# Routing the second half of the last experts inside their own stage, and GpSimd sending eight tiles' outputs ahead of the second half's rows

## What was changed

The routing of the second half leaves the stage before and is done in the first steps of the experts' own stage: VectorE draws two routing operations ahead of each part of a step, four in a step, ScalarE does the exponential in its step -2 and TensorE the counts in its step 0. VectorE's and ScalarE's steps from 32 on are straight code (before: from 40 on), VectorE's first 16 as well, and the three engines wait for the second half's experts ahead of them. GpSimd stores the outputs of tiles 0 to 7, waits for the routing, and then scatters the second half's rows. The kind with two experts per token (`top2`) keeps its order apart from where the loops are split.

```diff
--- before.py
+++ after.py
@@ -789,7 +789,7 @@
             sem(n) for n in ("exp_asked", "exp_ready", "selected", "counted", "counts_read"))
         self.routed, self.chain = sem("routed"), sem("chain")
         self.scattered, self.stored = scattered, stored
-        self.gated, self.relabelled = sem("gated"), sem("relabelled")
+        self.gated, self.relabelled, self.experts_known = sem("gated"), sem("relabelled"), sem("experts_known")
         self.links = [0]
         ctx.callback(mk.zero)
 
@@ -941,7 +941,8 @@
                 self.ends[now][0:1, :].unsqueeze(1).to_broadcast([1, T // 2, E_N]), ALU.is_ge))
         yield from link(red(self.expert_f[:, 0, :], self.passed[:, :, :], AX, ALU.add))
         yield from link(ts(self.expert_f[:, 1, :], self.expert_f[:, 0, :], float(E_N - 1), None, ALU.min))
-        yield from link(dve.tensor_copy(self.expert_of[:, h * (T // 2):(h + 1) * (T // 2)], self.expert_f[:, 1, :]))
+        dve.tensor_copy(self.expert_of[:, h * (T // 2):(h + 1) * (T // 2)], self.expert_f[:, 1, :]).then_inc(self.experts_known, 1)
+        yield
         if self.top2:
             dve.wait_ge(self.exp_ready, h + 1)
             yield from link(ts(small["z"][:, :], small["e2"][:, :], 1.0, None, ALU.add))
@@ -956,6 +957,7 @@
     MID = kind.ALL // 2
     START = MID + (36 if top2 else 8)
     ROOTS, APART = (START - 17, 13) if top2 else (START + 5, 8)
+    EARLY = 0 if top2 else 8
     w_up, w_down, b_up, b_down, expert_of, x_all, gate = f.w_up, f.w_down, f.b_up, f.b_down, f.expert_of, f.x_all, f.gate
 
     def experts_from(engine, ahead):
@@ -1002,6 +1004,7 @@
         shift = sb("shift", [P, 4, 4])
         out = sb("out", [P, 4, 4, D])
         xt_ps, up_ps, y_ps = ([ps(f"{n}{i}", [P, 512]) for i in range(2)] for n in ("xt", "up", "y"))
+        counts = ps("counts", [P, 512])
         loaded = [sem(f"x_loaded{i}") for i in range(2)]
         fetched = [sem(f"fetched{i}") for i in range(4)]
         out_stored = [sem(f"out_stored{i}") for i in range(4)]
@@ -1083,9 +1086,11 @@
             pool.iota(spare[:, :], pattern=[[P, kind.ALL]], base=0, channel_multiplier=1, allow_small_or_imprecise_dtypes=True).then_inc(numbered, 1)
             pool.wait_ge(numbered, 1)
             pool.tensor_scalar(spare[:, :], spare[:, :], float(K * B * S + 1), None, ALU.add).then_inc(numbered, 1)
-            for n in range(K * HALF):
-                f.scatter(pool, xs, 1, n)
             for t in range(kind.ALL):
+                if t == EARLY:
+                    pool.wait_ge(f.routed, 2)
+                    for n in range(K * HALF):
+                        f.scatter(pool, xs, 1, n)
                 pool.wait_ge(y_copied, t + 1)
                 pool.indirect_dma_start(ys, bass.IndirectOffsetOnAxis(ap=ids[:, t:t + 1], axis=0), y_all[:, t, :], None)\
                     .then_inc(stored[t // MID], 16)
@@ -1129,7 +1134,9 @@
                         mm = nc.tensor.matmul(y_ps[t.slot(2)][:, 0:D], h[:, t.slot(4), c, :], w_down[:, bass.ds(e_now, 1), c, :],
                                               start=(c == 0), stop=(c == FC - 1))
                     mm.then_inc(down_ready, 1)
-            skewed(pe, step, 3, 0, kind)
+                if not top2 and i.static and i.c == 0:
+                    f.count_tokens(pe, counts, 1)
+            skewed(pe, step, 3, 0, kind, pause=(MID, lambda: pe.wait_ge(f.experts_known, 2)))
 
         @block.scalar
         def _(act):
@@ -1155,6 +1162,8 @@
                         act.wait_ge(up_ready, t.count(less=2))
                     act.copy(xt[:, t.slot(2), :], xt_ps[t.slot(2)][:, 0:P]).then_inc(x_copied, 1)
                     act.copy(w_now[:, t.slot(2), :], w_up[:, bass.ds(e_ahead, 1), :].rearrange("p a n -> p (a n)")).then_inc(w_taken, 1)
+                if not top2 and i.static and i.c == -2:
+                    f.exponentials(act, 1)
                 t = i + 2
                 if t.exists():
                     if top2:
@@ -1171,7 +1180,7 @@
                     u, part = (i.c - START) // 8 - 1, (i.c - START) % 8
                     if u < 4 and part >= 4:
                         norm(2 * u + (part - 4) // 2, (0, 1) if part % 2 == 0 else (2, 3))
-            half_way(act, step, 3, 0, kind, MID)
+            half_way(act, step, 3, 0, kind, MID - 8, lambda: act.wait_ge(f.experts_known, 2))
             for u in range(4):
                 if START + 12 + 8 * u >= kind.ALL:
                     norm(2 * u, range(4))
@@ -1227,8 +1236,19 @@
                 dve.scalar_tensor_tensor(out=shift[:, s4, :], in0=mv[:, s4, :, 0], scalar=-1.0, in1=rstd[:, s4, :], op0=ALU.mult, op1=ALU.mult)\
                     .then_inc(shift_ready, 1)
 
+            routing = [f.select(dve, 1)]
+
+            def pull(n, i):
+                for _ in range(n if not top2 and i.static and i.c < 16 else 0):
+                    next(routing[-1], None)
+
             def step(i):
                 e_now, e_ahead = (None, None) if top2 else look(i)
+                if not top2 and i.static and i.c == 3:
+                    pull(64, i)
+                    f.keep_counts(dve, counts, 1)
+                    routing.append(f.place(dve, 1))
+                pull(2, i)
                 t = i + 2
                 if t.exists():
                     s2 = t.slot(2)
@@ -1279,7 +1300,7 @@
                         shifts(2 * u - 2)
                         shifts(2 * u - 1)
             dve.wait_ge(numbered, 2)
-            half_way(dve, step, 3, 0, kind, MID)
+            half_way(dve, step, 3, 0, kind, MID - 8, lambda: dve.wait_ge(f.experts_known, 2), peeled=16)
             if START + 32 + 3 >= kind.ALL:
                 shifts(N_G // 2 - 2)
                 shifts(N_G // 2 - 1)
@@ -1926,7 +1947,6 @@
                     f.count_tokens(pe, counts, 0)
 
             half_way(pe, step, 6, 3, Eights, middle)
-            f.count_tokens(pe, counts, 1)
 
         @block.scalar
         def _(act):
@@ -1981,7 +2001,6 @@
                 if i.static and i.c == begin:
                     f.exponentials(act, 0)
             half_way(act, step, 6, 3, Eights, middle)
-            f.exponentials(act, 1)
 
         @block.vector
         def _(dve):
@@ -2065,7 +2084,6 @@
 
             half_way(dve, step, 6, 1, Eights, middle)
             pull(64)
-            f.route(dve, counts, 1)
 
 
 def build(nc, a, out):
```

## The program it belongs to

```python
def _L1_ffn_ref(x, Wr, br, W1, b1, W2, b2):
    H, E, DFF = (128, 8, 512)
    xt = x.reshape(-1, Hd)
    logits = xt @ Wr + br
    probs = jax.nn.softmax(logits, axis=-1)
    gate = jnp.max(probs, axis=-1)
    idx = jnp.argmax(probs, axis=-1)
    h1 = jnp.maximum(jnp.einsum('th,ehf->etf', xt, W1) + b1[:, None, :], 0.0)
    ye = jnp.einsum('etf,efh->eth', h1, W2) + b2[:, None, :]
    onehot = jax.nn.one_hot(idx, n_exp, dtype=xt.dtype)
    y = jnp.einsum('te,eth->th', onehot, ye) * gate[:, None]
    return y.reshape(B, S, Hd)
...
x = _layernorm(x + _L1_ffn_ref(x, ...), axis=-1)
```

## The kernel as it stood

| | us |
|---|---|
| median of 3 runs | 1900.91 |
| lowest, highest | 1900.08, 1901.46 |
| the profiled execution | 1905.57 |
| its span | 1903.8 |
| TensorE matmul busy in the span | 1327.2 (70%) |
| VectorE busy | 1314.4 (69%) |
| ScalarE busy | 1105.8 (58%) |
| GpSimd busy | 1033.9 (54%) |

### Profiler output for the unedited kernel

The page is one execution under the profiler, slowest core; times in us unless marked ns, Lnnn a source line. Parts: engine busy times, 40 slices in busy tenths (PEclk is TensorE's granted clock), DMA queues, the critical chain, the costliest instruction groups (busy, mean ns, idle before and its releaser), DMA issues. The chain is left out here.

```text
span 1903.8 us, 59793 instructions
## 1 busy us (share of the span) xinstructions
PE 1327.2 (70%) x18195; PEld 1072.9 (56%) x18196; DVE 1314.4 (69%) x4812; ACT 1105.8 (58%) x3183; POOL 1033.9 (54%) x1500
## 2 busy tenths in 40 slices
PE   7999995988888856999740999700002887849990
PEld 5767763666666636999730677400001665639990
DVE  5999995677788764445625666488986677755574
ACT  4777773677767744777632555454444565636674
POOL 2777775233326775777772344225542453867663
PEclk9999997899989977999975999855555998979995
DMA  2444442311112222333535245400000421323344
GB/s 75 106 116 107 112 115 78 108 51 50 50 42 68 80 64 72 90 96 96 156 99 159 62 94 107 78 1 1 1 1 17 162 67 51 91 65 86 89 115 118
DMA packets 201594, 151.98 MB, mean 80 GB/s; under 512 B 20587, under 2 KB 188907, under 8 KB 201067
## 3 DMA queue, kind: packets, MB, share of 16 engines
q1 hardware_dynamic: 188130, 122.73, 24.8%
q0 software_dynamic: 13312, 27.49, 4.4%
HBM read 76.14 MB, written 65.14 MB: 74 GB/s over the span
## 5 line engine op out<-in xcount | busy, mean ns | idle before, releaser
L1120 PE MATMUL ffn_run_up_ps<-ffn_run_xt,ffn_run_w_now 128*128 128x128 f32 x1792 | 247.5, 282 | 25.8 <-ACT ffn_run_w_now L1157 12.3
L1090 POOL DMA_INDIRECT expert_outputs<-ffn_run_y_all,ffn_run_ids x224 | 217.8, 972 | 86.9 <-issue 48.1
L1120 PEld LDWEIGHTS ffn_run_up_ps<-ffn_run_xt,ffn_run_w_now 128*128 128x128 f32 x1792 | 223.1, 196 | 37.9 <-ACT ffn_run_xt L1156 27.1
L838 POOL DMA_INDIRECT tokens_by_expert<-ffn_x_all,ffn_dest x192 | 190.7, 993 | 53.3 <-issue 48.7
L392 POOL TENSOR_TENSOR cross_k_ex<-cross_kt,k_pack 128x256 f32<-128x256 f32 x128 | 76.4, 618 | 193.9 <-ACT cross_kt L591 193.6
L1129 PE MATMUL ffn_run_y_ps<-ffn_weights,ffn_run_h 128*128 x1216 | 173.2, 276 | 0.9 <-DVE ffn_run_y_all L1265 0.5
L1609 POOL TENSOR_TENSOR recur_parts<-ffn_weights,recur_cv 128x62 f32<-128x62 f32 (+30 forms) x62 | 93.4, 1507 | 140.0 <-DVE recur_cv L1688 140.0
L1855 PE MATMUL mixer_m_ps<-mixer_mine,mem_state_coef 128*64 128x64 f32 x4 | 0.5, 334 | 240.4 <-DVE mixer_off_in L1992 240.4
L1129 PEld LDWEIGHTS ffn_run_y_ps<-ffn_weights,ffn_run_h 128*128 128x128 f32 x1216 | 154.5, 193 | 1.3 <-issue 1.3
L1157 ACT COPY ffn_run_w_now<-ffn_weights 128x512 f32 x224 | 139.4, 623 | 0.1
L1855 PEld LDWEIGHTS mixer_m_ps<-mixer_mine,mem_state_coef 128*64 128x64 f32 x4 | 0.3, 204 | 240.5 <-DVE mixer_ones L1990 240.5
(11 more groups left out here) (330 smaller groups left out, 4562.9 us busy)
## 6 DMA issues: line engine op xcount, KB each, us to landing
ffn_run_x<-tokens_by_expert SPq DMA_DIRECT2D x56, 260.0 KB
tokens_by_expert<-fill_zeros SPq DMA_DIRECT2D x32, 292.5 KB, 2.8
ffn_run_yg<-expert_outputs SPq DMA_DIRECT2D x16, 512.0 KB, 4.3
memory_rows<-products_row SPq DMA_DIRECT2D x15, 390.0 KB, 10.1
ffn_weights<-memory_rows SPq DMA_DIRECT2D x15, 390.0 KB
tokens_by_expert<-fill_zeros SPq DMA_DIRECT2D x32, 162.5 KB, 2.6
ffn_weights<-in_pack_ffn SPq DMA_DIRECT2D x1, 4112.0 KB, 14.6
self_turned<-in_x_turned SPq DMA_DIRECT2D x64, 64.0 KB, 1.8
```

The lines of the kernel that those rows point to most:

```text
L838: pool.indirect_dma_start(xs[h], bass.IndirectOffsetOnAxis(ap=self.dest[:, r, t:t + 1], axis=0), self.x_all[:, t, :], None)\
L1090: pool.indirect_dma_start(ys, bass.IndirectOffsetOnAxis(ap=ids[:, t:t + 1], axis=0), y_all[:, t, :], None)\
L1120: mm = nc.tensor.matmul(up_ps[t.slot(2)][:, c * P:(c + 1) * P], w_now[:, t.slot(2), c * P:(c + 1) * P], xt[:, t.slot(2), :], start=True, s ...
```

## Measured

Slower: a run takes 0.58% more time than it did.

The changed kernel takes 1915.66 us (median of 4 runs, 1914.62 to 1918.32), the kernel before 1901.18 us (4 runs, 1900.08 to 1904.28). The two medians differ by 14.5 us. The ratio, 1.0058 with a 95% interval of 1.0035 to 1.008, says less, 11 us (7 to 15): it is what 1915.66 gives beside 1904.66 us, the median of 31 further runs of the kernel before. Slower it is by either. The changed kernel's profiled execution took 1914.62 us with a span of 1912.8 us.

The account below looks back on a forecast made before the run. GpSimd's DMA queue was taken to delay group 0's fetch and stop VectorE and TensorE: +10 us, with the 4 and 1.2 us inside it, and perhaps 1 us back from straight code. 1901 + 9 = 1910 us, between 1902 and 1916.

Parts of the forecast that it names:

- Taking the routing out of the gap frees 1.2 us, not 15: Handoff to the last stage: GpSimd's last row scatter ends at 1687.5 us, VectorE's routing at 1688.6, so only 1.2 us freed.
- The routing in the steps costs about 4 us, partly hidden: Last stage's first steps: VectorE waits for ScalarE's exponential, then needs 2.5 to 3 us a tile against 2.0; 4 us lost.
- From tile 7's output on, 32 scatters and 32 outputs at 1.26 us each make 81 us, and GpSimd has no slack: GpSimd's queue in the last stage: 64 issues from 1722 us take 81 us, so tile 39's output goes out at 1803.
- The first addition comes at 1810 us instead of 1800, +10 us: After tile 48: group 0's data arrives at 1810 us; VectorE waits in order and TensorE stands still, +10 us.
- Nothing after it gains: Rest of the last stage, after the wait for group 0's data: no time is won back there.
- Straight code may give back 1 us: The extra eight steps written as straight code in the last stage: may give back 1 us.

## Review

### Why the prediction was right, and where its steps missed

The prediction said 1910 us, between 1902 and 1916, and slower with a chance of 0.80; the time is 1915.66 us. Direction and main mechanism were right, and the size was helped by luck, as said below: the main cause of the slower time is GpSimd's order, which makes group 0's fetch late, and VectorE's in-order wait for it, which stops TensorE. With 8 scatters less in that queue the last stage of the changed kernel took 215.4 instead of 224.9 us, 9.5 of the 13.8 us that the change added to it; in the kernel before the same 8 scatters were worth at most 0.7 us. With the new order put alone into the kernel before, the stage grew by 7.4 us and the kernel by 0.38%. Point by point:

- **"Taking the routing out of the gap frees 1.2 us, not 15."** That it frees almost nothing was right, but the 1.2 us did not come either. In both kernels the next stage's first load starts 6.2 to 6.4 us after GpSimd's last row scatter does. The routing that ended 1.2 us after that scatter was hidden. The step that failed is counting the handoff from VectorE's end.
- **"The routing in the steps costs about 4 us, partly hidden."** It was mis-sized. Tile 7's output comes 31.5 us after the first load instead of 25.1 us, so 6.4 us, and nothing of it was hidden by then: 3.3 us are there at tile 0, because four of the seven routing operations ahead of tile 0's bias need an exponential that ScalarE does only after its copies and a table load, 1.28 + 0.42 us; the rest is lost in steps 3 to 7, where tiles come 1.7 to 3.6 us apart instead of 1.9. The forecast overlooked TensorE's clock: after 2.7 us without a matmul it was granted 0.50 again from 13 to 15 us after the first load, where the kernel before had 1.00, and tile 0's eight output matmuls took 1.91 us instead of 1.06, some 0.9 of the 3.3 us. With the wait for the fetch taken out by 8 scatters less, the kernel was still 0.22% slower than before: that is the routing's share, less what the steps behind it give back.
- **"From tile 7's output on, 32 scatters and 32 outputs at 1.26 us each make 81 us, and GpSimd has no slack."** Right: 64 issues at 1.274 us took 81.5 us. With only the order changed, the first addition came 112.39 us after the first load, as the sum of tile 7's time, the 64 issues, 2.3 and 3 us gives it; before it was 107.54 us. The Trainium skill, in "DMA: Bandwidth & Descriptors", section "Anatomy of one DMA — SWDGE (gpsimd) path", gives such a DMA a fixed cost of about 2.0 us, most of it the confirmation from the target memory. The trace agrees: SyncE's fetch, which waits for tile 39's output, starts 2.28 us after that output's issue; how much of it is the confirmation, no trace here shows.
- **"The first addition comes at 1810 us instead of 1800, +10 us."** From the first load it came at 118.9 us instead of 107.5, +11.4 us. Two errors of opposite sign nearly cancelled, by luck: tile 39's output went out 3.3 us later than forecast, chiefly since the routing cost more than assumed, and the data followed its fetch by 3.0 us and not 5. The forecast also took the fetch to follow close on tile 39's output before, at 1785 and 1794.5 us; in truth 8 us of slack lay between them, behind a token load of SyncE, and of the 15.7 us by which the order alone delays that output 4.9 us reached VectorE.
- **"Nothing after it gains", and nothing was charged after it either.** This is the term that the sum lacked. After 5.8 us without a matmul, TensorE ran at a granted clock of 0.50 to 0.54 from 1809 to 1815 us, and the stretch from tile 48 to tile 79 grew by 8.8 us although VectorE's first addition was only 6.5 us late behind tile 48: 2.3 us more, for the lower clock and the refilling of the pipeline, which these runs do not separate. Where the clock was 0.50, 8 matmuls of the first layer took 2.05 us instead of 1.06, and two tiles came 3.46 and 3.08 us apart instead of 1.85 and 1.87. With the order alone the stretch grew by 7.4 us for a wait of 4.8. The Trainium skill states the same two levels in "TensorE: Matmul & The Clock Gate", in the section on the HAM clock gate: 1.2 GHz after an idle stretch, 2.4 GHz once busy again. The trace agrees with its 0.50 and 1.00.
- **"Straight code may give back 1 us."** In the trace of a kernel with only that layout the stage was 1.0 us shorter; the time could not resolve it. In the changed kernel 1.6 us came back between tiles 7 and 48, 0.9 us of it unexplained.

The sum of the stage is 6.4 - 1.6 + 8.8 + 0.2 = 13.8 us, beside 14.5 us between the medians of the whole kernels and 11 us (7 to 15) by the ratio.

### What to carry to other kernels

Before work is moved out of a gap between stages, look for every engine's last act ahead of the gap: 15 us of routing looked exposed on VectorE and taking it out freed nothing, since GpSimd's queue ended within 1.2 us of it and the next stage's start followed GpSimd. When an engine issues DMAs back to back at a fixed price, count the issues up to the one that a later stage waits for: idle time put in front of such a queue comes out again at the other end, less the slack there (15.7 us in, 4.9 us out, with the order alone), and an in-order engine passes it on to the matmuls. A stall of a few microseconds in this matmul loop cost more than its length, waits of 6.4 and 4.8 us 8.8 and 7.4 us; the granted clock fell to 0.50 behind both.

### What the runs showed of the hardware that was not expected

GpSimd's indirect DMAs were issued more slowly in a part of the stretch in which VectorE did its routing. In the kernel before, four of them start 1.35 to 1.43 us apart (1674.59, 1676.02, 1677.37, 1678.75 us):

```profile
1674.59 1.13 POOL L838 DMA_INDIRECT tokens_by_expert<-ffn_x_all,ffn_dest  x1 [0.30 <-issue]
...
1676.02 1.05 POOL L838 DMA_INDIRECT tokens_by_expert<-ffn_x_all,ffn_dest  x1 [0.30 <-issue]
```

In the changed kernel, with VectorE idle in the same stretch, they start every 1.26 us:

```profile
1674.09 0.96 POOL L838 DMA_INDIRECT tokens_by_expert<-ffn_x_all,ffn_dest  x1 [0.30 <-issue]
1675.35 0.96 POOL L838 DMA_INDIRECT tokens_by_expert<-ffn_x_all,ffn_dest  x1 [0.30 <-issue]
1676.62 0.96 POOL L838 DMA_INDIRECT tokens_by_expert<-ffn_x_all,ffn_dest  x1 [0.30 <-issue]
```

A busy VectorE is not enough for it: the issues of 1685.12 and 1686.38 us in the kernel before are 1.26 us apart too, while VectorE works on tables of the same 256 elements. What slows the others is not shown. Over the ten issues of that stretch it is about half a microsecond, the only gain of the emptied gap that the traces show.

From the end of GpSimd's last scatter to its first operation in the next stage 5.3 us pass in both kernels ("5.30 <-POOLq" above), and in the changed kernel no engine's work in the trace fills them.
